# A macaron layer's hand-ordered kernel: a new order of steps, and most of the zero-filling moved behind the weights

## The chip, the cores and the metric

One Trainium2 chip, one of its cores. The metric is device microseconds of one execution of the kernel. The engines are TensorE (PE in the profile, its weight loads PEld), VectorE (DVE), ScalarE (ACT), GpSimd (POOL) and SyncE (SP), which issues most DMAs.

## The reference

The input x is 4 sequences of 512 tokens of width 128. Two halves of a mixture of experts stand around a Mamba layer, each with a residual:

```python
x = x + 0.5 * ffn(layernorm(x))      # 8 experts, two for each token, F = 512
x = x + mamba(layernorm(x))          # state of 16 for each of 256 channels
x = x + 0.5 * ffn(layernorm(x))      # same weights as the first
# ffn: scores = x @ gate.T; top two with masked softmax; for each expert e:
#      out += w_tok * ((silu(x @ w1[e].T) * (x @ w3[e].T)) @ w2[e].T)
# mamba: xz = x @ in_proj; u = silu(conv(xs)); dt, B, C from u @ x_proj
#      for t: h = h * exp(dt*A) + dt*u*B;  y = h . C
#      out = ((y + u*D) * silu(z)) @ out_proj
```

## The kernel before

The tokens lie in 16 tiles of 128. **The experts' part** runs in six groups of tiles (`GROUPS`): groups 0 to 2 are the first half (4, 4 and 8 tiles), groups 3 to 5 the second (8, 4 and 4). For a group the tokens are normalised (`stats` on DVE, `rstd` on POOL, `nmr` on DVE, `norm` on ACT), turned and multiplied with the gate on PE; DVE picks each token's two experts and its slot (`choose`, `place`, and `weigh` with `gate_exp` on ACT for the weights). A block takes `up_a` and `up_b` on PE (three products each, of x and w13 in two parts), `act` on ACT, `h` on DVE, `turn_h` on PE, `hT` on ACT, `down` on PE; after four blocks `evac` on ACT and `store`. POOL then gathers each token's two rows and DVE adds them (`combine`).

**The Mamba part** runs sequence by sequence (batches 0 to 3). Between `norm` and the scans lie `turn_mid`, `conv`, `x_dbl` and `dt_proj` on PE, the softplus steps `sp_exp`, `sp_ln` on ACT and `sp_one`, `sp_mask`, `sp_rest`, `sp_dt` on DVE, and `dtu` on POOL. Then come 16 states; for each PE spreads a row of B and of C, ACT makes `decay`, DVE makes `drive`, `scan` and `read` (the tile `prod`), and POOL adds to y (`y_add`). `gate_y`, `out_proj` and `out_add` close a batch. Group 3 needs batches 0 and 1, group 4 batch 2, group 5 batch 3.

**What sets the order.** `plan()` writes one list of steps for each engine: it replays `steps()`, with a duration written by hand for each step, and takes among the steps ready within `LOOK` the one with the best priority. A priority is the longest way to the end plus a number from the table `AHEAD`, which came from a search. Each engine runs its list in that order; a step that waits on a semaphore holds back all behind it on its engine. One PSUM bank, `scratch`, serves all small products in turn (`USE`).

**At the start** SP issues x of batch 0, the first four w13 pieces, the zeros (six DMAs over both `x_slots`), x of batches 1 to 3, the other four w13 pieces, w2, and eight late constants. ACT and DVE split w13 into two parts (`split_hi`, `split_lo`); the first `up_a` waits for all of them.

Of the kernel before, what the change touches and what calls it, by code (L numbers as in the profile page):

```python
# [76 lines left out]
ZERO_DMAS = 2 * -(-MOST_B // (2 * TILES))  # L77
SCRATCH_STAGES = ("turn", "gate", "rank", "turn_x", "turn_mid", "conv", "x_dbl", "dt_proj", "in_proj", "out_proj")
HOP = 0.1
SLOWED = 0.55  # L80
# [9 lines left out]
    ('turn_x', 0): -181, ('x_hi', 0): -6, ('x_lo', 0): 95, ('up_a', 0): -78, ('up_b', 0): -74, ('act', 0): 226,  # L90
    ('h', 0): -258, ('turn_h', 0): -50, ('hT', 0): 123, ('down', 0): -74, ('evac', 0): 45, ('store', 0): -40,
    ('gather', 0): 52, ('stats', 'ffn', 1): 42, ('rstd', 'ffn', 1): 122, ('nmr', 'ffn', 1): -428,
    ('norm', 'ffn', 1): 276, ('turn', 1): -41, ('xT', 1): 122, ('gate', 1): 224, ('score', 1): 1, ('choose', 1): -222,
    ('rank', 1): -12, ('place', 1): 20, ('regs', 1): -381, ('scatter', 1): 326, ('gate_exp', 1): 53,
    ('load_x', 1): 477, ('turn_x', 1): -484, ('x_hi', 1): -364, ('x_lo', 1): 291, ('up_a', 1): -1814, ('up_b', 1): -2,
    ('act', 1): -35, ('h', 1): 451, ('turn_h', 1): -1812, ('hT', 1): -40, ('down', 1): -64, ('evac', 1): -14,
    ('store', 1): 129, ('gather', 1): 25, ('rstd', 'ffn', 2): -64, ('norm', 'ffn', 2): 273, ('turn', 2): -802,
    ('xT', 2): -1, ('gate', 2): -750, ('rank', 2): -550, ('place', 2): -65, ('regs', 2): -10, ('scatter', 2): 29,
    ('weigh', 2): 103, ('gate_exp', 2): 68, ('load_x', 2): -67, ('turn_x', 2): -1767, ('x_hi', 2): 376,
    ('x_lo', 2): 390, ('up_a', 2): 65, ('up_b', 2): -50, ('act', 2): 302, ('h', 2): 994, ('turn_h', 2): 42,  # L100
    ('hT', 2): 113, ('down', 2): -47, ('evac', 2): 291, ('store', 2): 6, ('gather', 2): -155, ('combine', 2): -515,
    ('stats', 'ffn', 3): -10, ('nmr', 'ffn', 3): 104, ('norm', 'ffn', 3): 179, ('turn', 3): 221, ('xT', 3): 181,
    ('gate', 3): -167, ('score', 3): 78, ('choose', 3): -836, ('rank', 3): 30, ('place', 3): 87, ('regs', 3): 78,
    ('scatter', 3): -21, ('weigh', 3): -772, ('gate_exp', 3): -4, ('turn_x', 3): -181, ('x_hi', 3): 14,
    ('x_lo', 3): -84, ('up_a', 3): -203, ('up_b', 3): -332, ('act', 3): -3, ('h', 3): -124, ('turn_h', 3): -209,
    ('hT', 3): 6, ('down', 3): -290, ('evac', 3): 102, ('store', 3): 213, ('gather', 3): -25, ('combine', 3): 110,
    ('out', 0): 113, ('out', 1): 236, ('stats', 'ffn', 4): -327, ('rstd', 'ffn', 4): 5, ('nmr', 'ffn', 4): -121,
    ('norm', 'ffn', 4): -42, ('turn', 4): -169, ('xT', 4): -33, ('gate', 4): 91, ('score', 4): -109,
    ('choose', 4): 30, ('rank', 4): 160, ('place', 4): -9, ('regs', 4): -3, ('scatter', 4): -8, ('weigh', 4): 217,
    ('gate_exp', 4): 142, ('load_x', 4): 224, ('turn_x', 4): -400, ('x_hi', 4): -109, ('x_lo', 4): -79,  # L110
    ('up_a', 4): -553, ('up_b', 4): -335, ('act', 4): 5, ('h', 4): 76, ('turn_h', 4): -553, ('down', 4): -538,
    ('store', 4): -1, ('gather', 4): 8, ('combine', 4): -144, ('out', 2): 412, ('stats', 'ffn', 5): 42,
    ('rstd', 'ffn', 5): -16, ('nmr', 'ffn', 5): -9, ('norm', 'ffn', 5): 1, ('turn', 5): 42, ('xT', 5): 77,
    ('gate', 5): -307, ('score', 5): 404, ('choose', 5): 734, ('rank', 5): -455, ('place', 5): 148, ('regs', 5): 66,
# [25 lines left out]
    ('drive', 3): -200, ('decay', 3): -240, ('scan', 3): -149, ('C', 3): -364, ('read', 3): -156, ('y_add', 3): 118,  # L140
    ('out_proj', 3): -35, ('out_add', 3): -2,
}

# [1210 lines left out]
```

## Time and profile before

| | |
|---|---|
| median of 3 runs | 699.26 us (694.6, 699.54, 699.26) |
| the profiled execution | 699.67 us, its span 697.5 us |
| busy, of the span | PE 70%, DVE 74%, ACT 61%, POOL 44% |
| mean granted TensorE clock | 0.87 of full speed |
| DMA | 35.5 MB moved, mean 51 GB/s, 316 and 374 GB/s in the first two of 40 slices |

All times below are microseconds from the span's start. No engine is busy throughout, so the shares are read stretch by stretch.

### The profile page before, as it was taken

What the parts mean: (1) busy time and instruction counts of PE and PEld (TensorE: products, weight loads), DVE (VectorE), ACT (ScalarE), POOL (GpSimd) and SP (SyncE); (2) the same over time, 40 slices, a digit from 0 to 9 for tenths busy, and PEclk for the clock granted to TensorE, in tenths of its full rate; (3) what the DMA queues carried; (4) which work ended last, traced back from release to release, by engine and by line L of the source; (5) the groups of instructions that cost most, each with busy time, mean ns of one, the idle gap of its engine ahead of it and who ended that gap; (6) DMA issues with size and microseconds to landing.
All of it is one profiled execution on the core that took longest, in us unless ns stands there. A gap on an engine that the chain in (4) does not pass through costs nothing. (4 is left out here: it accounts for less than half of the span.)

```text
span 697.5 us, 8921 instructions
## 1 busy us (share of the span) xinstructions
PE 487.8 (70%) x2468; PEld 340.6 (49%) x2468; DVE 515.5 (74%) x791; ACT 428.0 (61%) x627; POOL 305.8 (44%) x226
## 2 busy tenths in 40 slices
PE   1069898956878988842553674167987889979990
PEld 1058786544656556620211341034666567767870
DVE  4725237169997889999999879999998999643311
ACT  4245646397876879875356645549886884443540
POOL 1513033613372424358833526863437447643004
PEclk9999999888998999975675766559999999999995
DMA  8921121110110000001000000120001111213101
GB/s 316 374 61 39 54 72 39 50 46 16 32 56 28 16 16 16 16 19 29 25 0 0 0 1 23 34 64 16 27 15 43 50 42 35 76 60 101 54 16 57
DMA packets 41021, 35.50 MB, mean 51 GB/s; under 512 B 3976, under 2 KB 35984, under 8 KB 40976
## 3 DMA queue, kind: packets, MB, share of 16 engines
q1 hardware_dynamic: 36880, 26.54, 11.8%
q0 software_dynamic: 4096, 8.40, 4.2%
q8 instruction: 24, 0.39, 0.2%
q14 instruction: 21, 0.17, 0.1%
HBM read 19.72 MB, written 15.20 MB: 50 GB/s over the span
## 5 line engine op out<-in xcount | busy, mean ns | idle before, releaser
L721 POOL TENSOR_TENSOR y<-y,prod 128x1024 f32<-128x1024 f32 x64 | 151.5, 2367 | 175.1 <-DVE prod L1291 151.6
L1282 DVE TENSOR_TENSOR_SCAN state<-decay,drive 128x1024 f32<-128x1024 f32 x64 | 146.2, 2284 | 8.8 <-DVE drive L1268 7.2
L1214 DVE TENSOR_TENSOR h<-act,ps_b 128x512 f32<-128x512 f32 x106 | 72.1, 680 | 98.5 <-PE ps_b L936 68.8
L970 PE MATMUL ps_d<-w_sb,hT 128*128 x848 | 117.9, 283 | 12.5 <-ACT hT L790 11.4
L970 PEld LDWEIGHTS ps_d<-w_sb,hT 128*128 128x128 f32 x848 | 109.6, 195 | 29.5 <-issue 24.7
L870 ACT ACTIVATE decay<-dt,a_neg 128x512 f32<-128x512 f32 (+1 forms) x128 | 86.0, 714 | 33.7 <-DVE state L1282 32.8
L705 POOL DMA_INDIRECT y_got<-y_slots,slot x64 | 62.5, 977 | 93.3 <-DMA y_slots<-y_sorted 76.8
L790 ACT ACTIVATE hT<-ps_t 128x512 f32<-128x512 f32 x106 | 63.1, 595 | 65.1 <-PE ps_t L958 56.0
L693 POOL DMA_INDIRECT x_slots<-normed,slot x64 | 65.6, 1025 | 74.0 <-DVE slot L1173 57.4
L784 ACT ACTIVATE act<-ps_a 128x512 f32<-128x512 f32 x106 | 63.3, 597 | 35.0 <-DVE h L1214 18.1
L1268 DVE TENSOR_TENSOR drive<-dtu,drive 128x1024 f32<-128x1024 f32 x64 | 78.2, 1222 | 4.2 <-PE drive L1014 4.0
L1291 DVE TENSOR_TENSOR prod<-state,ps_C 128x1024 f32<-128x1024 f32 x64 | 77.8, 1215 | 3.4 <-PE ps_C L1022 1.6
L958 PE MATMUL ps_t<-const,h 128*128 128x128 f32 x424 | 68.0, 284 | 6.8 <-DVE h L1214 3.2
L1014 PE MATMUL drive<-bc,pick_bf 96*128 96x512 bf16 x64 | 28.9, 452 | 55.7 <-DVE state L1282 55.7
L934 PE MATMUL ps_a<-w_hi,x_hi 128*128 x106 | 54.8, 517 | 17.0 <-ACT act L784 12.1
L958 PEld LDWEIGHTS ps_t<-const,h 128*128 128x128 f32 x424 | 49.6, 144 | 23.0 <-DVE h L1214 12.1
L1022 PE MATMUL ps_C<-bc,pick_bf 96*128 96x512 bf16 x64 | 28.3, 442 | 37.8 <-DVE prod L1291 31.8
L934 PE MATMUL ps_b<-w_hi,x_hi 128*128 x106 | 50.4, 475 | 6.2 <-issue 3.8
L870 ACT ACT_TABLE_LOAD x35 | 44.9, 1283 | 7.7 <-DVE state L1282 7.1
L1014 PEld LDWEIGHTS drive<-bc,pick_bf 96*128 96x128 bf16 x64 | 6.7, 104 | 77.2 <-issue 75.5
L935 PE MATMUL ps_a<-w_lo,x_hi 128*128 x106 | 43.9, 414 | 0.0
L936 PE MATMUL ps_a<-w_hi,x_lo 128*128 x106 | 43.8, 413 | 0.0
(128 smaller groups left out, 779.0 us busy)
## 6 DMA issues: line engine op xcount, KB each, us to landing
x_sorted<-x_slots SPq DMA_DIRECT2D x22, 256.0 KB, 2.7
y_slots<-y_sorted SPq DMA_DIRECT2D x22, 256.0 KB, 2.2
decay<-w SPq DMA_DIRECT2D x8, 512.0 KB, 7.6
x_slots<-y_got SPq DMA_DIRECT2D x4, 512.0 KB, 8.8
w_sb<-w SPq DMA_DIRECT2D x8, 256.0 KB, 8.6
x_sorted<-x_slots SPq DMA_DIRECT2D x6, 192.0 KB, 2.5
y_slots<-y_sorted SPq DMA_DIRECT2D x6, 192.0 KB, 2.0
res<-x SPq DMA_DIRECT2D x4, 256.0 KB, 10.4
```

The lines of the kernel that those rows point to most:

```text
L693: nc.gpsimd.indirect_dma_start(x_slots[n % 2][0:128 * blocks(n), :], bass.IndirectOffsetOnAxis(ap=slot[:, n % 2, k:k + 1], axis=0), normed ...
L721: nc.gpsimd.tensor_tensor(y[:, :, :], y[:, :, :], prod[:, n % 2], ALU.add).then_inc(y_added, 1)
L784: nc.scalar.activation(act[:, :], ps_a[:, :], ACT.Silu).then_inc(act_done, 1)
L790: nc.scalar.activation(hT[:, :], ps_t[:, :], ACT.Copy).then_inc(hT_done, 1)
L870: nc.scalar.activation(decay[:, n % RING_A, i * L + i:(i + 1) * L], dt[:, b % 2, i, i:], ACT.Exp, scale=a_neg[:, i, s:s + 1]).then_inc(dec ...
L934: nc.tensor.matmul(bank_[:, :], x_hi[:, m % 2, j, :], w_hi, start=True, stop=False)
L958: last = nc.tensor.transpose(tile(ps_t, f), h[:, q % 2, f * 128:(f + 1) * 128], eye)
L970: last = nc.tensor.matmul(tile(ps_d, j), hT[:, f * 128:(f + 1) * 128], w2_sb[:, bass.ds(e, 1), f, :], start=(f == 0), stop=(f == FC - 1))
L1214: TT(h[:, q % 2, :], act[:, :], ps_b[:, :], ALU.mult).then_inc(h_done, 1)
L1268: TT(drive[:, :, :], dtu[:, b % 2], ps_B.unsqueeze(1).broadcast_to([128, DH, L]), ALU.mult).then_inc(drive_done, 1)
L1282: nc.vector.tensor_tensor_scan(state_sb[:, :, :].rearrange("p i l -> p (i l)"), decay[:, n % RING_A, :], drive[:, :, :].rearrange("p i l - ...
L1291: TT(prod[:, n % 2], state_sb[:, :, :], ps_C[:, :].unsqueeze(1).broadcast_to([128, DH, L]), ALU.mult).then_inc(prod_done, 1)
```

## The change

The table `AHEAD` is replaced, and with it the whole order of steps. The planner's durations and rules change (a DVE step that shares a port with POOL now ends its own time after POOL's running step). SP fills only the first group's 15 blocks with zeros early, by two DMAs; x of batches 1 to 3 and the other four zero DMAs follow w2 and the constants. Group 0's scatter waits for the first zeros, groups 1 and 2 and the first gather for the rest (the zeros' source tile is the gather's target).

```diff
-ZERO_DMAS = 2 * -(-MOST_B // (2 * TILES))
+ZERO_FIRST = -(-blocks(0) // (2 * TILES))
+ZERO_REST = -(-MOST_B // (2 * TILES)) - (-(MOST_B - blocks(0)) // (2 * TILES))
 HOP = 0.1
-SLOWED = 0.55
 LOOK = 0.3
...
-    ('x_in', 1): -3, ('x_in', 2): 10, ('x_in', 3): 31, ('late_in',): 1, ('zero_in',): -32, ('w2_in',): -268,
...
+    ('x_in', 0): 21, ('x_in', 1): -182, ('x_in', 2): 243, ('x_in', 3): -63, ('zero_in',): 14, ('zero_rest',): -517,
...
-        op("in", 0.0, ("x_in", b), lag=4.5 + (24.5 + b) * (b > 0))
-    op("in", 0.0, ("late_in",), lag=36.0)
-    op("in", 0.0, ("zero_in",), lag=18.0)
-    op("in", 0.0, ("w2_in",), lag=30.0)
+        op("in", 0.0, ("x_in", b), lag=4.5 + (25.0 + b) * (b > 0))
+    op("in", 0.0, ("late_in",), lag=28.0)
+    op("in", 0.0, ("zero_in",), lag=14.0)
+    op("in", 0.0, ("zero_rest",), lag=33.0)
+    op("in", 0.0, ("w2_in",), lag=26.0)
...
-        op("DVE", 0.45 * nt, ("stats",) + key, *source)
-        op("POOL", 2.0, ("rstd",) + key, ("stats",) + key, alone=True)
+        op("DVE", 0.34 * nt, ("stats",) + key, *source)
+        op("POOL", 1.5, ("rstd",) + key, ("stats",) + key, alone=True)
...
         for k in range(nk):
-            op("POOL", 1.26, ("scatter", n, k), ("place", n, 5), k > 0 and ("scatter", n, k - 1), n < 2 and ("zero_in",),
+            op("POOL", 1.26, ("scatter", n, k), ("place", n, 5), k > 0 and ("scatter", n, k - 1), n == 0 and ("zero_in",),
+               n in (1, 2) and ("zero_rest",),
...
-    def beside(start, us, until):
-
-        return start + us / SLOWED if us <= (until - start) * SLOWED else start + us + (until - start) * (1 - SLOWED) if until > start else start + us
-
     def offer(s):
-        at[s] = max((end[a] + (HOP if ops[a][0] != ops[s][0] else 0.03 - ops[a][3]) for a in ops[s][2]), default=0.0)
+        at[s] = max((end[a] + (HOP if ops[a][0] != ops[s][0] or ops[s][0] == "DVE" else 0.03 - ops[a][3]) for a in ops[s][2]), default=0.0)
         can[ops[s][0]].append(s)
 
     def open_to(last, s):
...
-        return all(a in end or a == s or (level[a] < level[s] and open_to(a, s)) for a in ops[last][2])
+        return all(a in end or a == s or (not ops[a][6] and level[a] < level[s] and open_to(a, s)) for a in ops[last][2])
...
         if alone and e == "DVE":
-            stop = beside(start, us, port["POOL"])
-        if alone and e == "POOL" and port["DVE"] > start:
-            longer = beside(start, port["DVE"] - start, stop) - port["DVE"]
-            clock["DVE"] += longer
-            port["DVE"] += longer
+            stop = max(stop, port["POOL"] + us)
...
+            def zero(i, k0, k1, done):
+
+                n = 2 * TILES
+                for k in range(k0, k1, n):
+                    end = min(k + n, k1)
+                    flat = x_slots[i][128 * k:128 * end, :].rearrange("(p k) h -> p (k h)", p=128)
+                    sp.dma_start(flat, zeros[:, 0:(end - k) * H]).then_inc(done, 16)
...
                 if e == STAGING - 1:
                     sp.wait_ge(zeros_set, 1)
-                    n = 2 * TILES * H
-                    for i in range(2):
-                        flat = x_slots[i].rearrange("(p k) h -> p (k h)", p=128)
-                        for at in range(0, MOST_B * H, n):
-                            end = min(at + n, MOST_B * H)
-                            sp.dma_start(flat[:, at:end], zeros[:, 0:end - at]).then_inc(zeros_out, 16)
-                    for b in range(1, B):
-                        sp.dma_start(res[:, b * TILES:(b + 1) * TILES, :], xv[:, b * TILES:(b + 1) * TILES, :]).then_inc(x_in[b], 16)
+                    zero(0, 0, blocks(0), zeros_first)
                 if e == E - 1:
                     for i in range(E):
                         sp.dma_start(w2_sb[:, i], w2[:, i]).then_inc(w2_in, 16)
@@ -634,6 +632,10 @@
                                      (dt_w, dt_proj), (out_w, out_proj)):
                         at = (slice(None),) * len(dst.shape)
                         sp.dma_start(dst[at], src).then_inc(late_in, 16)
+                    for b in range(1, B):
+                        sp.dma_start(res[:, b * TILES:(b + 1) * TILES, :], xv[:, b * TILES:(b + 1) * TILES, :]).then_inc(x_in[b], 16)
+                    zero(1, 0, MOST_B, zeros_rest)
+                    zero(0, blocks(0), MOST_B, zeros_rest)
...
                 if k == 0:
                     pool.wait_ge(place_done, placed(n, 5))
-                    if n < 2:
-                        pool.wait_ge(zeros_out, 16 * ZERO_DMAS)
+                    if n == 0:
+                        pool.wait_ge(zeros_first, 16 * ZERO_FIRST)
+                    elif n <= 2:
+                        pool.wait_ge(zeros_rest, 16 * ZERO_REST)
                     if n >= 2:
...
+                if n == 0 and k == 0:
+                    pool.wait_ge(zeros_rest, 16 * ZERO_REST)```

Three places in the order. The first is **PE around the Mamba preparation of batch 0**; `scratch<-const,tok` is `turn_mid`, `scratch<-xm,conv_w` the convolution. Before:

```order
L934 MATMUL ps_b<-w_hi,x_hi 128x512
L935 REGISTER_ALU
L935 MATMUL ps_b<-w_lo,x_hi 128x512
L936 MATMUL ps_b<-w_hi,x_lo 128x512
L978 MATMUL scratch<-const,tok 128x128 x4
L917 TENSOR_LOAD expert_i
L987 MATMUL scratch<-xm,conv_w 128x512 x4
L928 ISA
L970 MATMUL ps_d<-w_sb,hT 128x128
```

The same place now:

```order
L976 MATMUL ps_d<-w_sb,hT 128x128
L984 MATMUL scratch<-const,tok 128x128 x4
L934 ISA
L940 MATMUL ps_a<-w_hi,x_hi 128x512
L941 REGISTER_ALU
L941 MATMUL ps_a<-w_lo,x_hi 128x512
L942 MATMUL ps_a<-w_hi,x_lo 128x512
L993 MATMUL scratch<-xm,conv_w 128x512 x4
L934 ISA
L940 MATMUL ps_b<-w_hi,x_hi 128x512
```

The register load of group 2 has left the place between the two and stands behind the first state's two small products now; half a block's up-projection is there instead. Ahead of this place, 17 instead of 15 blocks have had their up-projections when the first group's last `down` comes, and both turns, both gate products and the ranking of group 2 stand ahead of it too; they stood behind it.

The second is **DVE at the end of batch 1's scans**. Before, the preparation of batch 2 (`tok`, `bc`, `sp_one` and so on) begins two scans ahead of the last:

```order
L1282 SCALAR_TENSOR_TENSOR state<-decay,drive 128x1024
L1226 SCALAR_TENSOR_TENSOR res<-y_got,share,res 128x128 x4
L1291 TENSOR_TENSOR prod<-state,ps_C 128x1024
L1268 TENSOR_TENSOR drive<-dtu,drive 128x1024
L1232 TENSOR_TENSOR tok<-scratch,bc 96x512
L1282 SCALAR_TENSOR_TENSOR state<-decay,drive 128x1024
L1236 CAST bc<-tok 32x512
L1237 CAST bc<-tok 32x512
L1238 TENSOR_TENSOR bc<-tok,bc 32x512
L1291 TENSOR_TENSOR prod<-state,ps_C 128x1024
L1244 TENSOR_SCALAR sp_one<-dtu 128x512
L1268 TENSOR_TENSOR drive<-dtu,drive 128x1024
```

Now, from the last scan of batch 1 (the order's name for a scan is the one with `state`):

```order
L1288 SCALAR_TENSOR_TENSOR state<-decay,drive 128x1024
L1238 TENSOR_TENSOR tok<-scratch,bc 96x512
L1297 TENSOR_TENSOR prod<-state,ps_C 128x1024
L1242 CAST bc<-tok 32x512
L1243 CAST bc<-tok 32x512
L1244 TENSOR_TENSOR bc<-tok,bc 32x512
L1232 SCALAR_TENSOR_TENSOR res<-y_got,share,res 128x128 x4
L1303 TENSOR_TENSOR y<-y,silu_z 128x1024
L1250 TENSOR_SCALAR sp_one<-dtu 128x512
L1255 SCALAR_TENSOR_TENSOR sp_ln<-sp_one,sp_ln 128x512
L1259 TENSOR_TENSOR sp_one<-sp_one,dtu 128x512
L1264 TENSOR_TENSOR sp_ln<-sp_ln,sp_one 128x512
```

The preparation now begins behind the last scan, and the softplus steps, which ended ahead of the last `prod`, all stand between it and batch 2's first `drive`, with six other steps (a `combine`, `gate_y`, `out_add`, two `stats` and a `nmr`).

The third is **DVE at the start**, from the last step of group 0's weights to the first `x_lo`. Before:

```order
L1201 RECIPROCAL share<-share 128x2x4
L1060 TENSOR_TENSOR w_lo<-decay,w_hi 128x1024 x3
L1083 BN_STATS stats<-res 128x6 x4
L1086 BN_AGGR mv<-stats 128x2 x4
L1083 BN_STATS stats<-res 128x6 x8
L1086 BN_AGGR mv<-stats 128x2 x8
L1060 TENSOR_TENSOR w_lo<-decay,w_hi 128x1024
L1206 TENSOR_TENSOR x_lo<-scratch,x_hi 128x512
```

Now:

```order
L1207 RECIPROCAL share<-share 128x2x4
L1066 TENSOR_TENSOR w_lo<-decay,w_hi 128x1024 x2
L1074 TENSOR_TENSOR conv_w<-conv_w,prod 128x1024
L1070 TENSOR_SCALAR a_neg<-a_neg 128x32
L1066 TENSOR_TENSOR w_lo<-decay,w_hi 128x1024
L1089 BN_STATS stats<-res 128x6 x4
L1092 BN_AGGR mv<-stats 128x2 x4
L1089 BN_STATS stats<-res 128x6 x8
L1092 BN_AGGR mv<-stats 128x2 x8
L1098 SCALAR_TENSOR_TENSOR nmr<-mv,rstd 128x4
L1066 TENSOR_TENSOR w_lo<-decay,w_hi 128x1024
L1212 TENSOR_TENSOR x_lo<-scratch,x_hi 128x512
```

Two steps that need the late constants now stand ahead of the last two `w_lo`, and group 1's `nmr`, which needs POOL, ahead of the last. ACT has its own step on the constants (`a_neg`) between the sixth and the seventh `split_hi`.

## Rows read from the trace of the kernel before

**Rows 1.** Busy time by stretch: PE, PEld, DVE, ACT, POOL; clock, DMA share, GB/s

```profile
43.00:94.60 51.60, 48.53 (x301) 40.87 (x300) 18.88 (x54) 29.19 (x53) 7.80 (x8) 1.00 0.14 42
94.60:156.70 62.10, 51.82 (x258) 37.04 (x258) 30.77 (x82) 38.88 (x59) 27.02 (x28) 0.89 0.18 53
156.70:278.20 121.50, 101.09 (x499) 68.67 (x499) 108.27 (x108) 97.30 (x136) 49.02 (x28) 0.94 0.09 26
278.20:376.10 97.90, 50.21 (x173) 23.29 (x171) 93.71 (x101) 61.14 (x85) 57.55 (x37) 0.70 0.06 16
376.10:487.20 111.10, 60.14 (x193) 31.13 (x194) 102.19 (x126) 65.98 (x92) 58.23 (x39) 0.68 0.07 22
487.20:597.40 110.20, 94.26 (x547) 70.42 (x547) 104.12 (x131) 81.54 (x118) 58.96 (x36) 0.98 0.13 37
597.40:679.60 82.20, 76.01 (x482) 64.56 (x480) 32.18 (x94) 39.06 (x67) 23.79 (x25) 0.98 0.21 60
```

**Rows 2.** Costliest groups on DVE: busy, mean ns | idle before, who ended it

```profile
L1282 DVE TENSOR_TENSOR_SCAN state<-decay,drive 128x1024 f32<-128x1024 f32 x64 | 146.2, 2284 | 8.8 <-DVE drive L1268 7.2 <-issue 0.3 <-ACT decay L870 0.3
...
L1206 DVE TENSOR_TENSOR x_lo<-scratch,x_hi 128x512 fp32r<-128x512 f32 (+1 forms) x28 | 18.3, 653 | 20.2 <-ACT x_hi L777 20.2
```

**Rows 3.** The chain that ended last, PE in the last stage: start, duration

```profile
601.36 0.44 PE ps_t L958 x4
601.79 0.23 PE ps_a L934
...
603.20 0.89 PE ps_d L970 x8
...
605.66 1.05 PE scratch L900 x8
...
614.25 3.80 issue
```

**Rows 4.** Timeline of PE between batch 0's turn and its second convolution

```profile
116.85 0.60 PE L978 MATMUL scratch<-const,tok 128*128 128x128 f32 x4
120.68 6.45 PE L987 MATMUL scratch<-xm,conv_w 128*128 128x512 f32 x8 [3.23 <-issue]
...
127.91 3.70 PE L987 MATMUL scratch<-xm,conv_w 128*128 128x512 f32 x8
```

**Rows 5.** Timeline of ACT at 58, of PE at 63: a switch of table

```profile
58.41 1.28 ACT L770 ACT_TABLE_LOAD   x1
59.70 0.26 ACT L770 ACTIVATE gap<-gap 128x64 f32<-128x64 f32 x1
...
63.00 0.49 PE L934 MATMUL ps_a<-w_hi,x_hi 128*128 x1 [0.26 <-ACT act L784]
```

**Rows 6.** Timeline of DVE at batch 0's first scan

```profile
155.72 0.69 DVE L1214 TENSOR_TENSOR h<-act,ps_b 128x512 f32<-128x512 f32 x1 [1.53 <-PE ps_t L958]
```

**Rows 7.** Waits of DVE in batch 0's scans, 156.7 to 278.2: total, times, longest

```profile
DVE drive L1268 <- PE drive L1014: 4.0, 3, 2.5
DVE h L1214 <- issue: 3.7, 1, 3.7
DVE h L1214 <- PE ps_b L936: 1.5, 2, 1.3
```

**Rows 8.** Timeline of DVE at 421: group 3's first weight step

```profile
421.27 0.28 DVE L1190 SCALAR_TENSOR_TENSOR keep<-keep,gap 128x128 f32<-128x128 f32 x1
421.59 2.81 DVE L1191 TENSOR_TENSOR keep<-keep,hot 128x64 f32<-128x64 f32 x1
```

**Rows 9.** Timeline of DVE: the normalisations of batches 1 and 2

```profile
219.46 1.98 DVE L1092 SCALAR_TENSOR_TENSOR nmr<-mv,rstd 128x4 f32<-128x4 f32 x1
...
336.32 0.14 DVE L1092 SCALAR_TENSOR_TENSOR nmr<-mv,rstd 128x4 f32<-128x4 f32 x1
```

**Rows 10.** Timelines of ACT and DVE ahead of the first block

```profile
35.65 0.23 ACT L738 ACTIVATE a_neg<-a_neg 128x32 f32<-128x32 f32 x1 [7.88 <-DMA out_w<-out_proj]
...
40.66 0.69 DVE L1206 TENSOR_TENSOR x_lo<-scratch,x_hi 128x512 fp32r<-128x512 f32 x1 [8.41 <-ACT x_hi L777]
```

More of the change, by code:

```diff
@@ L90 @@
[L90 to L114, printed above, removed]
@@ L140 @@
[L140 to L141 removed]
+    ('x_in', 0): 21, ('x_in', 1): -182, ('x_in', 2): 243, ('x_in', 3): -63, ('zero_in',): 14, ('zero_rest',): -517,
+    ('w2_in',): -167, ('load_w',): -30, ('split_hi',): -165, ('split_lo',): -738, ('a_exp',): -68, ('a_neg',): -32,
+    ('conv_w',): 15, ('reset',): -998, ('stats', 'ffn', 0): 56, ('rstd', 'ffn', 0): 6, ('nmr', 'ffn', 0): -60,
@@ new lines @@
+    ('norm', 'ffn', 0): -431, ('turn', 0): -142, ('xT', 0): -86, ('gate', 0): -177, ('score', 0): -6,
+    ('choose', 0): -26, ('rank', 0): 23, ('place', 0): 10, ('regs', 0): -8, ('weigh', 0): -52, ('gate_exp', 0): 3,
+    ('load_x', 0): 5, ('turn_x', 0): 56, ('x_hi', 0): 105, ('x_lo', 0): -1067, ('up_a', 0): 2, ('up_b', 0): 14,
+    ('act', 0): -5, ('h', 0): -38, ('turn_h', 0): 6, ('hT', 0): 29, ('down', 0): -1, ('evac', 0): 13,
+    ('store', 0): -22, ('gather', 0): -377, ('combine', 0): 180, ('rstd', 'ffn', 1): -38, ('nmr', 'ffn', 1): -694,
@@ new lines @@
+    ('norm', 'ffn', 2): 86, ('turn', 2): 105, ('xT', 2): 199, ('gate', 2): 59, ('score', 2): 56, ('choose', 2): 98,
+    ('rank', 2): 63, ('place', 2): -14, ('regs', 2): -43, ('scatter', 2): -122, ('weigh', 2): -206,
+    ('gate_exp', 2): -467, ('load_x', 2): -96, ('turn_x', 2): 59, ('x_hi', 2): -274, ('x_lo', 2): 185,
+    ('up_a', 2): -379, ('up_b', 2): -27, ('act', 2): -297, ('h', 2): 394, ('turn_h', 2): -101, ('hT', 2): -143,
+    ('down', 2): -617, ('evac', 2): -129, ('store', 2): -4, ('gather', 2): 60, ('combine', 2): -132,
@@ new lines @@
+    ('stats', 'ffn', 3): 48, ('rstd', 'ffn', 3): -1, ('nmr', 'ffn', 3): -87, ('norm', 'ffn', 3): -39, ('gate', 3): 19,
+    ('choose', 3): 756, ('rank', 3): 64, ('place', 3): 756, ('regs', 3): -164, ('scatter', 3): 88,
+    ('weigh', 3): -1177, ('gate_exp', 3): 160, ('load_x', 3): -17, ('turn_x', 3): 48, ('x_hi', 3): -267,
+    ('x_lo', 3): 297, ('up_a', 3): 516, ('up_b', 3): 498, ('act', 3): 1365, ('h', 3): 289, ('turn_h', 3): 498,
+    ('hT', 3): 29, ('down', 3): 514, ('evac', 3): -546, ('store', 3): -51, ('gather', 3): -4, ('combine', 3): 19,
@@ new lines @@
+    ('down', 4): 28, ('evac', 4): -71, ('store', 4): 39, ('gather', 4): 114, ('combine', 4): -70, ('out', 2): 85,
+    ('stats', 'ffn', 5): 382, ('nmr', 'ffn', 5): 246, ('norm', 'ffn', 5): -74, ('turn', 5): -344, ('xT', 5): 464,
+    ('gate', 5): 277, ('score', 5): 195, ('choose', 5): 593, ('rank', 5): 119, ('place', 5): 178, ('regs', 5): -294,
+    ('scatter', 5): -73, ('weigh', 5): 118, ('gate_exp', 5): -47, ('load_x', 5): 53, ('turn_x', 5): -11,
+    ('x_hi', 5): 159, ('x_lo', 5): -180, ('up_a', 5): -11, ('up_b', 5): -11, ('act', 5): -43, ('h', 5): 37,
```

79 lines of the change are left out of this document (44 added, 35 removed).

## Prediction

> **What bounds the kernel now.** I read the busy time stretch by stretch first, cut where the first group's last `down` ends (94.6), where the first scan of each batch starts (156.7, 278.2, 376.1, 487.2), at the last `out_add` (597.4) and at the last `down` (679.6) [rows 1]. Three things limit in turn. From 43 to 94.6 it is PE: 48.53 busy of 51.60, group 0's 15 blocks and little else. From 94.6 to 156.7 no engine is full (PE 51.82 of 62.10, clock 0.89): that is one long chain, from the last `down` of group 0 by way of store, gather, combine and the Mamba preparation to the first scan. From 156.7 to 597.4 DVE is the bound, with 108.27 + 93.71 + 102.19 + 104.12 = 408.3 busy of 440.7, so 32.4 idle. From 597.4 to 679.6 it is PE again (76.01 of 82.20), and a fixed 17.9 follow (evacuation, store, eight gathers, combine, out).
>
> So three sums decide: how much later or earlier the first scan starts, how long DVE needs for the scans and what lies among them, and how much PE work is left at the last `out_add`. The sum is made against the profiled execution, 699.67 with a span of 697.5; that lies 0.4 above the median of the three runs, and the three spread over 4.9, so about 1% (7 us) is what a measurement of this kernel can tell from no change.
>
> **The start: zeros, x, constants.** The first block doesn't wait for the zeros or w13 but for the scatter and its reload: DVE stood idle 8.41 ahead of the first `x_lo` at 40.66 [rows 10]. Taking four zero DMAs and three of x out of the way of w13 therefore gains nothing by itself. The new waits matter more. ACT's step on the constants now stands ahead of two `split_hi`, DVE's two ahead of two `split_lo`, and x of batches 1 to 3 ahead of the last; behind them queue all splits and the first `up_a`. The constants landed at 35.65 [rows 10], behind all zeros and x; with seven transfers fewer ahead they land earlier, and even at 35.65 there are 5 us to 40.66, about what the steps queued behind need. SP's four later zero DMAs stand ahead of the first `load_x`, as other transfers did. I take 0, with 0 to +5 in the range.
>
> **The first group.** PE has more to do before the first group's last `down`: two blocks' up-projections, 12 products of 0.23 = 2.8; two turns of four transposes, 0.44 each by the row of `ps_t`, and two gate products of 1.05 [rows 3], 3.0; the second `turn_x` (four transposes) ahead of the first `up_a`, some 0.7 at the slow start. PE was full there, so nothing hides it: +6.5.
>
> **The chain to the first scan.** The register load of group 2 stood between `turn_mid` and the convolution. PE stood for 3.23 there, and the convolution behind it took 6.45, the second one 3.70 [rows 4]. The granted clock had fallen to its lower level, 1.2 GHz, after that stand. With the load moved behind the first state's products and half a block put in its place, 3.2 and 2.75 go: -6.0. Against that, PE has more foreign steps between `turn_mid` and `dt_proj`: four halves of an up-projection, a `turn_h` and a `down` before, five halves, two and two now, 4.1 and 6.2 by the prices of rows 3, so +2.1. And ACT has one more table load of 1.28 [rows 5] and an `act` of some 0.6 between the two softplus chains: +1.9. Ahead of the first scan, `h` of 0.69 and its wait of 1.53 [rows 6] now come before `drive` and not behind it: -2.2. Sum -4.2; as the load moves, PE stands elsewhere, ahead of `turn_h` of block 26, where ACT's softplus chain is late anyway. First scan: 6.5 - 4.2 = +2.3; bounds -2 (no PE loss) and +9 (the clock falls all the same, 2.75 twice, and the foreign steps twice).
>
> **The scans.** Two blocks more are done at the first scan, so DVE has two `h` of 0.69 [rows 6] and one `x_lo` of 0.65 [rows 2] fewer before the last `out_add`: -2.0. Group 3's weight steps move behind the last `read`. One of them took 2.81 beside POOL's running `y_add`, its neighbour 0.28 [rows 8]; the last `y_add` still runs when it starts now, so -1.5 of the 2.5; group 4's six short ones move behind the end, -1.0 by the same 0.28. `nmr` took 1.98 in one place and 0.14 in the other [rows 9], again with POOL busy or not; if some of these short steps now start when POOL is free, that is 0 to -5, and I take -1.5. `drive` followed at once by `scan` costs 0.2 and occurred 36 times (7.2) [rows 2]; the new order has some 16 fewer, but 17 more of `read` followed at once by `scan`, which waits for its own engine in the same way: 0.
>
> Most of the avoidable idle time lies in batch 0's scans: 4.0 for PE's small product behind blocks, 3.7 and 1.5 for `h` [rows 7]. PE was busy 101.09 of 121.5 there [rows 1]. Between the first small products of batch 0's second state and of batch 1 PE had 21 blocks' up-projections; it has 14 now, at 2.7 a block (six products, 0.44 and 0.89) some 19 less, spread over batches 1 and 2 where PE idles a third of the time or more. I take three quarters of the 9.2: -7; bounds 0 and -9.2.
>
> At the end of batch 1 stands the new wait. Before, batch 2's preparation began two scans ahead of the last, and DVE idled only 4.2 in that batch [rows 1]. Now nine DVE steps of batch 2, which wait on each other by way of ACT, stand between the last `read` and the first `drive`, with six unrelated steps for cover. Queued behind them are all scans of batch 2. Four table loads of 1.28 on ACT [rows 5] stand in that chain. I take +3, bounds 0 and +19 (below).
>
> Sum of the stretch: -2.0 - 1.5 - 1.0 - 1.5 - 7 + 3 = -10.0.
>
> **The last stage.** `down` of block 80 and `turn_h` of 81 are done before the last `out_proj`: -1.3 [rows 3]. The register load of group 5, 3.80 of PE [rows 3], is moved a few blocks but still stands in PE's row: 0. The weights of groups 3 and 4 bring four more table loads into this stage (seven for three). Where such a pair stood among group 0's blocks, PE lost 0.26 [rows 5]; I take +0.5, and 4 x 1.28 = +5.1 if nothing covers them. Sum -0.8.
>
> A load took 1.28 and the next ACTIVATE began 0.01 after its end [rows 5]. The Trainium skill (ScalarE: Activation LUTs, What ACT_TABLE_LOAD costs) gives 1283 ns for the load and another 1380 ns of drain, 2.66 us for each switch. This case's trace shows the first and not the second; by the page's figure the four loads would be 10.6, an estimate.
>
> **In all**: 2.3 - 10.0 - 0.8 = -8.5, so 691.2 against the profiled execution, and 691 is the forecast, 1.2% below the median. The whole order has nine table loads more (100 for 91), ten of them among batch 1's scans where ACT was busy 61.14 of 97.9 [rows 1]; they are hidden by that and cost nothing unless `decay` comes late.
>
> **Rivals.** First, **the waits come back elsewhere**: another order gives DVE its 32.4 idle in other places. For it speaks that only waits which the trace names can be argued away, and that a new order makes new ones that it can't show. Then -7 falls away: 691 + 7 = 698, no change. Second, **all batches run like batch 1**, where DVE idled 4.2 of 97.9 [rows 1]: over 440 that is 19, 13 less than now where I have counted 4 less: 691 - 9 = 682. Against it speaks that batches 0 and 3 carry the blocks. Third, the slower side: **batch 2's chain is exposed**. From `nmr` to the first scan batch 2 took 39.8 (336.3 to 376.1), hurried; batch 1, whose steps waited among others, 58.7 (219.5 to 278.2) [rows 1, 9]. The new order's DVE work between the same two points is about as long as the 39.8. Each us that the chain takes over that is added, and from some 51 on (3 + 8.5 over the 39.8) the kernel is slower than before by that alone; at batch 1's 58.7 it is 19 for my 3: 691 + 16 = 707. Fourth, **the last stage's table loads are not hidden**: 5.1 for 0.5, 696. For it speaks that each `act`, `h`, `turn_h`, `hT` is a chain with ACT twice in it; against it that ACT is busy 39.06 of 82.20 there [rows 1]. By the Trainium skill's 2.66 us for a switch (same page and section), an estimate, it would be 701.
>
> **Chances.** The forecast has 0.44, the waits that come back 0.27, the bigger gain 0.13, batch 2's chain 0.10, the table loads 0.06. Leaving out the third rival and the far end of the bounds of the start leaves 680 to 701. Faster by over 1% (below 692.3): seven tenths of the forecast's case, all of the bigger gain and a little of the first rival, 0.48. Slower (above 706.3): half of the third rival, and cases in which several small losses meet, 0.10. The rest is 0.42.
>
> **What would show it.** In the profile after, the first scan should start at about 159, with no stand of PE between `turn_mid` and a first convolution of some 3.7. DVE should wait under 5 in batch 0's scans for `drive` and `h`. Between the last `prod` of batch 1 and the next `drive` waits of DVE should sum to some 3. The last `out_add` should end near 590, and the time from there to the end should be 99 to 101. I am wrong if the first scan is past 165, if `split_hi` waits for the constants beyond 38, or if DVE's idle time in the scans is not below 27.

## The result, and the profile after

The changed kernel takes 690.54 us (median of 4 runs, 689.38 to 692.39), the kernel before 698.31 (4 runs, 694.6 to 699.54): ratio 0.990, 95% interval 0.9855 to 0.9945, so it is faster by about 1%. The forecast was 691.0. The profiled execution took 690.91, with a span of 688.9.

Busy time by stretch in the changed kernel, cut at the same events as [rows 1]: the first group's last `down`, the first scan of each batch, the start of the last `out_add`, the last `down`. Columns: start:end length, then PE, PEld, DVE, ACT, POOL; clock, DMA share, GB/s.

```profile
43.00:100.00 57.00, 53.71 (x351) 46.14 (x352) 25.43 (x85) 32.53 (x58) 7.82 (x8) 1.00 0.17 49
100.00:157.10 57.10, 52.14 (x277) 39.42 (x276) 26.25 (x59) 41.12 (x63) 27.20 (x28) 0.94 0.20 60
157.10:267.80 110.70, 79.13 (x333) 51.01 (x331) 102.61 (x100) 86.63 (x117) 47.02 (x28) 0.81 0.06 18
267.80:382.30 114.50, 69.28 (x290) 40.95 (x290) 108.58 (x127) 74.00 (x101) 62.41 (x41) 0.77 0.06 18
382.30:484.80 102.50, 55.97 (x161) 27.99 (x162) 91.52 (x99) 63.50 (x89) 56.43 (x35) 0.64 0.07 21
484.80:592.00 107.20, 95.98 (x576) 73.60 (x575) 104.61 (x133) 85.20 (x123) 56.47 (x36) 1.00 0.14 40
592.00:671.00 79.00, 73.54 (x468) 60.81 (x466) 33.03 (x101) 41.05 (x69) 24.62 (x26) 1.00 0.21 64
```

The first scan is where it was (157.1 for 156.7), although the first group ends 5.4 later. The scans up to the last `out_add` take 434.9 for 440.7, and the rest 96.9 for 100.1. Inside the scans the batches trade: batch 0's are 10.8 shorter, batch 1's 16.6 longer, batch 2's 8.6 and batch 3's 3.0 shorter. Blocks were moved from batch 0's scans into batch 1's (PE's busy time is 79.13 for 101.09 in the one and 69.28 for 50.21 in the other). DVE's busy time over the four is 407.3 for 408.3 and its idle time 27.6 for 32.4.

PE from batch 0's turn to its second convolution (start, duration):

```profile
121.82 0.60 PE L984 MATMUL scratch<-const,tok 128*128 128x128 f32 x4
122.18 0.47 PE L940 MATMUL ps_a<-w_hi,x_hi 128*128 x1
...
123.16 3.67 PE L993 MATMUL scratch<-xm,conv_w 128*128 128x512 f32 x8
126.27 0.80 PE L940 MATMUL ps_b<-w_hi,x_hi 128*128 x1
```

Against [rows 4]: no stand between turn and convolution, and 3.67 for 6.45.

Three groups of DVE in the scans (busy, mean ns | idle before, by whom). `res<-y_got,share,res` is the `combine`:

```profile
L1274 DVE TENSOR_TENSOR drive<-dtu,drive 128x1024 f32<-128x1024 f32 x63 | 77.1, 1224 | 8.8 <-PE drive L1020 8.8
L1220 DVE TENSOR_TENSOR h<-act,ps_b 128x512 f32<-128x512 f32 x54 | 36.4, 675 | 1.9 <-ACT act L790 1.1 <-issue 0.3
L1232 DVE SCALAR_TENSOR_TENSOR res<-y_got,share,res 128x128 f32<-128x128 f32 x28 | 18.3, 714 | 0.1
```

And the same groups before:

```profile
L1268 DVE TENSOR_TENSOR drive<-dtu,drive 128x1024 f32<-128x1024 f32 x63 | 77.0, 1222 | 4.1 <-PE drive L1014 4.0
L1214 DVE TENSOR_TENSOR h<-act,ps_b 128x512 f32<-128x512 f32 x56 | 37.8, 675 | 7.2 <-issue 4.3 <-PE ps_b L936 2.1 <-ACT act L784 0.6
L1226 DVE SCALAR_TENSOR_TENSOR res<-y_got,share,res 128x128 f32<-128x128 f32 x28 | 12.7, 513 | 0.0
```

Idle time ahead of `h` went (7.2 to 1.9), idle time ahead of `drive` came (4.1 to 8.8), and 28 `combine` instructions, the same work, cost 5.6 more. One place of that, first on DVE, then on POOL (start, duration):

```profile
181.26 0.67 DVE L1220 TENSOR_TENSOR h<-act,ps_b 128x512 f32<-128x512 f32 x1
181.84 5.31 DVE L1232 SCALAR_TENSOR_TENSOR res<-y_got,share,res 128x128 f32<-128x128 f32 x4
187.07 1.22 DVE L1274 TENSOR_TENSOR drive<-dtu,drive 128x1024 f32<-128x1024 f32 x1
```

```profile
181.71 5.02 POOL L727 TENSOR_TENSOR y<-y,prod 128x1024 f32<-128x1024 f32 x2
```

Four instructions that take some 0.3 each took 5.31, while POOL ran two queued `y_add`: two of the four took 2.4. In the changed kernel five of them took 2.33 to 2.44; in the kernel before two were long (2.97 and 2.46).

At the start, DVE ahead of the first block, against [rows 10]:

```profile
42.34 0.69 DVE L1212 TENSOR_TENSOR x_lo<-scratch,x_hi 128x512 fp32r<-128x512 f32 x1 [5.48 <-ACT x_hi L783]
```

The first `x_lo` starts 1.7 later than before in this pair of executions. In a second profiled execution of each (below) it starts at 40.78, and at 41.11 before.

### The profile page after: what moved, and what is told of

Same layout as the page of the kernel before. It is cut to its first block and busy times, and to the rows that moved or that the text cites. A ratio compares the mean times of both kernels' runs of the same rounds, so it can differ in the third digit from the quotient of the medians.

```text
span 688.9 us, 8931 instructions
## 1 busy us (share of the span) xinstructions
PE 484.1 (70%) x2468; PEld 343.3 (50%) x2468; DVE 517.0 (75%) x791; ACT 437.9 (64%) x636; POOL 306.2 (44%) x226
## 5 line engine op out<-in xcount | busy, mean ns | idle before, releaser
L727 POOL TENSOR_TENSOR y<-y,prod 128x1024 f32<-128x1024 f32 x64 | 151.8, 2372 | 161.4 <-DVE prod L1297 142.7
L1288 DVE TENSOR_TENSOR_SCAN state<-decay,drive 128x1024 f32<-128x1024 f32 x64 | 146.2, 2284 | 8.1 <-DVE drive L1274 3.6
L1220 DVE TENSOR_TENSOR h<-act,ps_b 128x512 f32<-128x512 f32 x106 | 72.2, 681 | 82.3 <-PE ps_b L942 40.3
L976 PE MATMUL ps_d<-w_sb,hT 128*128 x848 | 117.4, 282 | 7.1 <-ACT hT L796 6.0
L976 PEld LDWEIGHTS ps_d<-w_sb,hT 128*128 128x128 f32 x848 | 108.1, 195 | 19.8 <-issue 16.0
L697 POOL DMA_INDIRECT x_slots<-normed,slot x64 | 64.9, 1013 | 62.8 <-DVE slot L1179 46.3
L790 ACT ACTIVATE act<-ps_a 128x512 f32<-128x512 f32 x106 | 63.3, 597 | 36.3 <-PE ps_a L942 24.5
L1274 DVE TENSOR_TENSOR drive<-dtu,drive 128x1024 f32<-128x1024 f32 x64 | 78.3, 1224 | 10.3 <-PE drive L1020 8.8
L1297 DVE TENSOR_TENSOR prod<-state,ps_C 128x1024 f32<-128x1024 f32 x64 | 77.8, 1216 | 1.8
L1020 PE MATMUL drive<-bc,pick_bf 96*128 96x512 bf16 x64 | 29.0, 453 | 58.0 <-DVE state L1288 50.9
L964 PEld LDWEIGHTS ps_t<-const,h 128*128 128x128 f32 x424 | 51.9, 146 | 23.5 <-issue 8.2
L940 PE MATMUL ps_a<-w_hi,x_hi 128*128 x106 | 54.2, 511 | 8.0 <-ACT act L790 5.2
L940 PE MATMUL ps_b<-w_hi,x_hi 128*128 x106 | 50.9, 480 | 1.8 <-DVE h L1220 1.6
L1020 PEld LDWEIGHTS drive<-bc,pick_bf 96*128 96x128 bf16 x64 | 6.8, 107 | 80.5 <-issue 75.9
L790 ACT ACT_TABLE_LOAD x33 | 42.3, 1283 | 4.0 <-DVE h L1220 3.3
L942 PE MATMUL ps_a<-w_hi,x_lo 128*128 x106 | 44.0, 415 | 0.0
```

Source lines behind the costliest of these rows:

```text
L697: nc.gpsimd.indirect_dma_start(x_slots[n % 2][0:128 * blocks(n), :], bass.IndirectOffsetOnAxis(ap=slot[:, n % 2, k:k + 1], axis=0), normed ...
L727: nc.gpsimd.tensor_tensor(y[:, :, :], y[:, :, :], prod[:, n % 2], ALU.add).then_inc(y_added, 1)
L790: nc.scalar.activation(act[:, :], ps_a[:, :], ACT.Silu).then_inc(act_done, 1)
L940: nc.tensor.matmul(bank_[:, :], x_hi[:, m % 2, j, :], w_hi, start=True, stop=False)
L964: last = nc.tensor.transpose(tile(ps_t, f), h[:, q % 2, f * 128:(f + 1) * 128], eye)
L976: last = nc.tensor.matmul(tile(ps_d, j), hT[:, f * 128:(f + 1) * 128], w2_sb[:, bass.ds(e, 1), f, :], start=(f == 0), stop=(f == FC - 1))
```

## The experiments

The theory was that the order of steps makes the whole gain and the moved transfers only delay the start. The first four runs test that and its terms. Ratios are to the kernel before, with their 95% intervals in brackets.

**The new order with the old transfers.**

```diff
                     zero(0, 0, blocks(0), zeros_first)
+                    zero(0, blocks(0), MOST_B, zeros_rest)
+                    zero(1, 0, MOST_B, zeros_rest)
+                    for b in range(1, B):
+                        sp.dma_start(res[:, b * TILES:(b + 1) * TILES, :], xv[:, b * TILES:(b + 1) * TILES, :]).then_inc(x_in[b], 16)
...
-                    for b in range(1, B):
-                        sp.dma_start(res[:, b * TILES:(b + 1) * TILES, :], xv[:, b * TILES:(b + 1) * TILES, :]).then_inc(x_in[b], 16)
-                    zero(1, 0, MOST_B, zeros_rest)
-                    zero(0, blocks(0), MOST_B, zeros_rest)
```

> The new order of steps, with all zeros and x(1) to x(3) issued early again, as before the change. Theory (the order alone makes the gain, the moved transfers only delay the start): the first up-projection starts at 41.6 instead of 43.9, as in the kernel before, and the time is 688.5 (686 to 692), at most 2 faster than the changed kernel; the constants land late again, near 35.6, and if ACT and DVE, which have their steps on them ahead of the last splits, are held by that, the start is no better than 44 and the time 691 to 693. Rival (the transfers make the gain, since w13 and the constants come earlier): most of the 8 us is lost, 696 to 699.

Measured: 690.78 (689.68 to 691.98), ratio 0.990 [0.9877, 0.9922]: the changed kernel's time. ACT at the constants:

```profile
36.08 0.23 ACT L744 ACTIVATE a_neg<-a_neg 128x32 f32<-128x32 f32 x1 [10.52 <-DMA out_w<-out_proj]
36.21 1.99 ACT L740 ACTIVATE w_hi<-decay 128x1024 fp32r<-128x1024 f32 x2
```

The constants are late again, ACT stands 10.52 for them with two `split_hi` behind, and the first `x_lo` starts at 43.0. So the gain isn't the transfers'; and in the new order, which puts the steps on the constants ahead of the last splits, early zeros cost no less than late ones do (the first `x_lo` starts at 42.34 and 40.78 in two executions of the changed kernel).

**The old order with the new transfers.** The table, the costs and the planner are those of before, the SP code and the waits on zeros those of the changed kernel.

> The old order of steps, with the new order of transfers: only the first group's zeros early, w2, constants, x(1) to x(3) and the other zeros behind. Theory (the order alone): 698 to 702, the old time and up to 2 more because the scatter of group 0 again lands some 1.7 later behind the queued zeros. Rival (the transfers): 690 to 694.

Measured: 699.34 (694.7 to 700.51, 12 runs), ratio 1.0015 [0.9993, 1.0036]. The transfers give nothing by themselves: it is the new order that makes the gain.

**The register load put back ahead of the convolution.**

```diff
     ORDER = plan()[0]
+    move("PE", [("regs", 2)], ("conv", 0, 0))
```

(`move(engine, steps, s)` takes steps out of an engine's row and puts them ahead of `s`.)

> The changed kernel with one step moved back: PE's register load of group 2 stands between batch 0's turn and the first convolution again. Theory (the stand of PE there lengthened the chain by itself and by the fall of the granted clock behind it): PE stands about 3.2 there, the first convolution takes some 6.4 instead of 3.7 and shows half clock, the first scan starts at 162 to 163 instead of 157.1, and the time is 694 to 697. Rival A (the stand costs only its own 3.2, the clock stays up because more blocks surround it): first scan at 160, time 692 to 694. Rival B (the chain's end is set by ACT's softplus steps or by POOL's gathers, and the stand is covered): no change, 689 to 692.

Measured: 692.18 (690.2 to 693.13), ratio 0.9917 [0.9892, 0.9941]. PE there:

```profile
121.49 0.60 PE L993 MATMUL scratch<-const,tok 128*128 128x128 f32 x4
121.85 0.47 PE L949 MATMUL ps_a<-w_hi,x_hi 128*128 x1
122.16 0.39 PE L950 MATMUL ps_a<-w_lo,x_hi 128*128 x1
122.39 0.40 PE L951 MATMUL ps_a<-w_hi,x_lo 128*128 x1
...
124.39 3.67 PE L1002 MATMUL scratch<-xm,conv_w 128*128 128x512 f32 x8 [1.59 <-issue]
```

The stand is 1.59, not 3.2 (three products now lie between turn and load), the clock stays at 1.00, and the first scan starts at 158.3, later by 1.2. From the first group's last `down` to the first scan it is 58.6, for 57.0 in each of the eight other profiled executions of the new order, so a stand of 1.59 costs 1.6 there. Time and interval are too close to the changed kernel's to call a difference. The theory's price of 5 to 6 falls, for the load in this place; the old stand of 3.2 did not come back, so this run doesn't price it.

**The kernel before once more**, to see its convolution in another execution.

> The kernel before, unchanged, for another profiled execution of it. Its runs spread over 5 us while the changed kernel's spread over 3. Theory (the granted clock at batch 0's first convolution falls in some executions and not in others, behind the same stand of PE of 3.2): where the convolution takes 3.7 and not 6.45, the first scan starts 2 to 4 earlier against the first group's last down and the execution takes 694 to 697; where it takes 6.45, 698 to 700. Rival (the convolution is slow in every execution of this order of transfers): 6.45 again, and the spread comes from elsewhere.

Measured: the profiled execution took 695.24, the ten runs have a median of 698.98. PE:

```profile
117.13 0.60 PE L978 MATMUL scratch<-const,tok 128*128 128x128 f32 x4
120.96 3.67 PE L987 MATMUL scratch<-xm,conv_w 128*128 128x512 f32 x8 [3.22 <-issue]
```

The same stand as in [rows 4], 3.22, and behind it a convolution at the full 2.4 GHz. The busy time within that convolution, first in the execution that the prediction read, then here (the granted clock is the third number from the end, 0.50 and 1.00):

```profile
121.00:124.60 3.60, 3.60 (x5) 1.50 (x5) 0.69 (x1) 0.06 (x1) 2.69 (x4) 0.50 0.17 55
```

```profile
121.00:124.60 3.60, 3.60 (x10) 1.68 (x11) 0.69 (x1) 0.34 (x1) 2.69 (x4) 1.00 0.14 43
```

The old order with the new transfers shows the fast convolution too: 3.23 and 3.67. From the end of the first group's last `down` (where PE begins the next step) to the first scan these two took 59.2 each (94.8 to 154.0 here), the execution that the prediction read 62.2 (94.5 to 156.7). So 3.0 of that stretch isn't in every execution of the old order: one of three profiled ones had it. All nine profiled executions of the new order have a first convolution of 3.67. Executions of the old order at a mean clock of 0.877 to 0.882 took mostly 694 to 698, those at 0.868 to 0.872 took 698.4 to 700.5. Whether the latter lost their time at this convolution isn't shown.

**Three combines moved off `y_add`.**

```diff
+    move("DVE", [("combine", 1, 0, 0)], ("scan", 0, 4))
+    move("DVE", [("combine", 2, 0, 0)], ("scan", 1, 10))
+    move("DVE", [("combine", 2, 1, 0)], ("read", 1, 14))
```

> The changed kernel with three combines (of group 1, and two of group 2) one DVE step or two earlier in DVE's row, at places where POOL issues gathers or is idle and runs no y_add. In the changed kernel five of their instructions took 2.33 to 2.44 instead of 0.34, each until POOL's running y_add ended. Theory (an instruction of this form on DVE stands until POOL's tensor operation is over, and the new order put three more of them there than the old): all 28 take 0.34 to 0.40 between the first scan and the last out_add, DVE's busy time there falls by 10, and the time by 5 to 10, to 681 to 686. Rival (the long ones only move the waiting: y_add, POOL's backlog or PE's products are late next): busy falls and idle rises by as much, 688 to 691.

Measured: 686.09 (685.0 to 687.09), ratio 0.9832 [0.9809, 0.9855], just above the theory's range. The group:

```profile
L1243 DVE SCALAR_TENSOR_TENSOR res<-y_got,share,res 128x128 f32<-128x128 f32 x28 | 11.3, 464 | 0.1
```

7.0 less than 18.3. Two instructions still stood (2.45 and 1.60, of the two second combines, which weren't moved), and `sp_one` of batch 3 now stood for 2.58 where it hadn't before. Between the same two events DVE's busy time fell by 5.2 (402.1 for 407.3), the scans by 4.7 (430.2 for 434.9) and the time by 4.4: most of what DVE doesn't stand is paid back.

**Four more steps moved off `y_add`**, behind the scan that follows the read.

```diff
+    move("DVE", [("combine", 1, 0, 1), ("stats", "mid", 1)], ("h", 33))
+    move("DVE", [("sp_one", 1, 1)], ("h", 35))
+    move("DVE", [("combine", 2, 0, 1)], ("stats", "mid", 2))
+    move("DVE", [("sp_one", 3, 0)], ("sp_mask", 3, 0))
```

> The kernel with the three combines moved ahead, and four more steps of DVE moved from behind a read to behind the scan after it, where y_add should be over: the other combine of group 1 with the statistics behind it, the second combine of group 2, and sp_one of batch 1 and of batch 3, which stood for 2.15, 1.3, 1.12 and 2.18 over their shortest. Theory (each stand is paid in full by DVE, which bounds the scans): these four stands are gone, DVE's busy time from the first scan to the last out_add falls by some 6 more, the time from 686.1 to 680 to 683. Rival (the later steps lengthen the chains that hang on them, batch 1's and 2's preparation, or POOL's rstd now blocks y_add): 685 to 689.

Measured: 682.61 (681.35 to 684.1), ratio 0.9785 [0.9755, 0.9816]. Scans and last stage of the changed kernel, then of this one:

```profile
157.10:592.00 434.90, 300.37 (x1357) 193.54 (x1356) 407.32 (x456) 309.33 (x427) 222.32 (x137) 0.81 0.08 24
592.00:688.90 96.90, 73.59 (x468) 60.81 (x466) 35.31 (x109) 41.55 (x70) 32.19 (x34) 0.91 0.21 62
```

```profile
157.10:584.00 426.90, 299.70 (x1353) 192.19 (x1351) 396.93 (x457) 309.09 (x426) 222.22 (x137) 0.81 0.09 25
584.00:682.10 98.10, 75.01 (x468) 62.30 (x466) 35.32 (x109) 41.51 (x70) 31.98 (x34) 0.90 0.21 61
```

DVE's busy time in the scans falls by 10.4 in all and the scans by 8.0; idle time takes 2.4 back. One of the moves gave nothing, as the rival had it: behind the later combine of group 1, batch 0's scans took 107.6, against 107.1 without that move, and a wait had come in its place:

```profile
184.70 1.22 DVE L1312 TENSOR_TENSOR prod<-state,ps_C 128x1024 f32<-128x1024 f32 x1 [0.70 <-POOL y L742]
188.73 0.69 DVE L1235 TENSOR_TENSOR h<-act,ps_b 128x512 f32<-128x512 f32 x1 [2.80 <-ACT act L805]
```

**The later zeros behind the second reload.**

```diff
-                    zero(1, 0, MOST_B, zeros_rest)
-                    zero(0, blocks(0), MOST_B, zeros_rest)
...
                 sp.dma_start(x_sorted[:, m % 2, 0:width(m), :], rows[:, at:at + width(m), :]).then_inc(x_sorted_in[m % 2], 16)
+                if m == 1:
+                    zero(1, 0, MOST_B, zeros_rest)
+                    zero(0, blocks(0), MOST_B, zeros_rest)
```

> The changed kernel with the later zeros queued behind the second reload of sorted x on SP instead of ahead of the first. Theory (the queued zeros delay the first group's scatter, and so its reload and the first block, by about 1.7): the scatter's last row lands near 36, the first x_lo starts at 40 to 40.8 instead of 42.3, the first up-projection near 42, and the time is 688 to 690. Rival (the scatter's landing is set by POOL's issues alone, or x_lo is then held by the last split): x_lo at 41.5 to 42.5 and 690 to 692, no change.

Measured: 686.74 (685.35 to 688.13), ratio 0.9846 [0.9814, 0.9878], better than the theory's range. SP's queue and POOL's last scatter in the changed kernel and then here:

```profile
24.05 1.91 SPq L636 DMA_DIRECT2D res<-x  x3
26.00 4.90 SPq L615 DMA_DIRECT2D x_slots<-y_got  x4
37.66 6.99 SPq L647 DMA_DIRECT2D x_sorted<-x_slots  x4
33.16 0.96 POOL L697 DMA_INDIRECT x_slots<-normed,slot  x1 [0.30 <-issue]
```

```profile
23.64 1.80 SPq L636 DMA_DIRECT2D res<-x  x3
34.58 0.92 SPq L645 DMA_DIRECT2D x_sorted<-x_slots  x2
35.54 2.62 SPq L615 DMA_DIRECT2D x_slots<-y_got  x4
32.33 0.96 POOL L698 DMA_INDIRECT x_slots<-normed,slot  x1 [0.31 <-issue]
```

POOL ends its last scatter issue at 34.12 in the first and at 33.29 in the second; the reload, which waits for the scatter to land, goes out 3.5 and 1.3 later. The first `x_lo` starts at 39.20, the first scan at 155.0; the scans take 433.2 and the last stage 96.6. So the queued zeros did delay the scatter's landing, by some 2.2: in the six profiled executions of the new order with these transfers the reload went out 3.5 to 4.4 after the last issue, in the two with the zeros behind it 1.3. In the kernel before, whose first scatter waits until all zeros have landed, it was 1.6 (34.35 to 36.00).

**The weights of groups 3 and 4 back among the scans.**

```diff
+    move("DVE", [("weigh", 3, 0)], ("read", 3, 10))
+    move("DVE", [("weigh", 3, 1), ("weigh", 3, 2), ("weigh", 3, 3), ("weigh", 4, 0)], ("read", 3, 12))
+    move("DVE", [("weigh", 4, 1), ("weigh", 4, 2), ("weigh", 4, 3)], ("read", 3, 14))
+    move("ACT", [("gate_exp", 3)], ("decay", 3, 13, 1))
+    move("ACT", [("gate_exp", 4)], ("decay", 3, 15, 1))
```

> The changed kernel with the weight steps of groups 3 and 4 among the last scans of batch 3, ahead of reads, and their exponentials on ACT next to decays, where the exponential's table is loaded anyway. Theory (the table loads in the last stage are hidden, as forecast with 0.5 for four of them): four loads of 1.28 fewer, the stretch from the last out_add to the end falls from 96.9 by 0.5 to 1.5, while the scans' stretch grows by up to 2.5 for the steps moved into it: 690 to 693. Rival (the loads lie on the chain of act, h, turn_h and hT and are paid): the last stretch falls by 4 to 5, and the time to 686 to 689.

Measured: 693.35 (691.62 to 695.66, 12 runs), ratio 0.9939 [0.9917, 0.996], just above the theory's range.

```profile
158.10:595.50 437.40, 299.82 (x1350) 192.24 (x1350) 408.19 (x462) 306.43 (x425) 221.85 (x137) 0.80 0.08 24
595.50:692.60 97.10, 73.71 (x470) 61.19 (x468) 34.61 (x102) 38.84 (x67) 31.94 (x34) 0.93 0.21 62
```

The last stage takes 97.1 for 96.9, so without these loads it is no shorter; in the other executions of the new order it took 96.6 to 98.5. Only two of the four loads lay in this stage (at 600.34 and 604.28), the other two just ahead of it (586.80, 588.51). The scans take 437.4 for 434.9. DVE's busy time there grows by 0.9, in which `sp_one` of batch 3 now stands for 2.58 and `keep` no longer for 2.08; the rest is idle time.

**Both gains together**, and the changed kernel beside it on the same chip.

> The two edits that gained by themselves, together: the seven steps of DVE moved off y_add, and the later zeros queued behind the second reload. They act in different stretches (the scans, and the start ahead of them). Theory (both are on the path that sets the end): the gains add, 690.5 less 7.9 less 3.8 = 678.8, range 677 to 681. Rival (with the start 2 to 3 earlier or the scans shorter, another chain is late, that of batch 1's or 2's preparation): 681 to 684.

> The changed kernel itself, beside the one with both edits on the same chip, for a closer base: 689.5 to 691.5.

Measured: 680.63 (679.46 to 681.4), ratio to before 0.9765 [0.9732, 0.9799], and 689.68 (686.86 to 691.01), ratio 0.9899 [0.9867, 0.9932]. The first scan starts at 154.0, the scans take 426.7, the last stage 97.9. The gains nearly add: 9.05 below the changed kernel, for 11.7 as the sum of the two single gains. In this profiled execution of the changed kernel the reload went out at 36.25 and not 37.66, so some of the single gain at the start was a matter of the execution compared with. This version beats both kernels.

## Why the prediction came out

The total was right and most of its terms weren't. The start and the scans were forecast too low by 1.7 and 4.2, the first group, the chain and the last stage too high by 2.6, 1.0 and 2.4; that these errors cancel to 0.1 is luck. The third column has the pair that the prediction was made against, the fourth a second profiled execution of each kernel: the kernel before once more (span 693.0) and the changed kernel beside both gains (684.8), on different chips.

| term | forecast | measured | measured again |
|---|---|---|---|
| start | 0 | +1.7 | -0.3 |
| first group's last `down` | +6.5 | +3.9 | +4.2 |
| chain to the first scan | -4.2 | -5.2 | -2.2 |
| scans to the last `out_add` | -10.0 | -5.8 | -6.4 |
| last stage | -0.8 | -3.2 | -3.5 |
| sum | -8.5 | -8.6 | -8.2 |

**The start** failed in the step that took SP's later zeros for harmless "as other transfers did". The new waits on constants and x, which I thought mattered more, didn't bind: DVE's row still ended in a wait for the scatter (5.48 ahead of `x_lo`). The landing came some 2.2 later for these zeros, but POOL's issues ended earlier in some executions, and the first `x_lo` started anywhere from 40.8 to 42.3. With the zeros behind the reload it started at 39.2 in both runs.

**The first group** costs 3.9 (42.34 to 100.1, for 40.66 to 94.5), 2.6 less than forecast. The second `turn_x` took 0.6 of the 0.7; from the first product to the last `down` it is 56.2 for 52.9. PE idled there as long as before (3.2 and 3.1), and the trace has the 12 more products and the two more turns and gate products; but PE's busy time rose by 3.2 and not by 5.8, since the others took less on average (transposes of `turn_h` 273 ns for 290, the first products of a block 502 for 515). Why they did stays open. In four of the nine profiled executions of the new order the group took about 1 longer than that.

**The chain** was right in size partly by luck. Of the -5.2, 3.0 goes with the slow convolution of the execution that the prediction read; two others of the old order had the same stand and one of 3.67. In the new order it took 3.67 all nine times, so the change may spare the old order the longer convolution, but how often that came isn't known, and the -2.75 can't be counted in full. Against the two with 3.67 the chain falls from 59.2 to 57.0, by 2.2; the forecast without its clock term is -1.5. The -3.2 for the stand wasn't tested by itself, since the load put back stood for 1.59 only.

**The scans.** The forecast split into DVE's work (-6.0) and its waits (-4.0). The waits came to -4.8. The waits for `h` went, as expected, though no run moves the blocks alone, so that they went with the blocks is argued from the trace. The third rival didn't come: from batch 1's last `read` to batch 2's first `drive` DVE waited 1.0, for a PE product. Work came to -1.0. Fewer blocks gave -1.9 (forecast -2.0), the weight steps some -2.0 (-2.5), `nmr` -3.9 (-1.5, bounds 0 to -5): 4.7 before and 0.8 after. The missing term is `combine`, +5.6; the rest, +1.2, is spread over small groups. I had seen in [rows 8, 9] that short DVE steps stand beside POOL's `y_add` and argued that moved ones may escape it, but didn't ask which other steps of that kind the order puts there. It is the largest single loss in the scans: moving such steps away gained 4.4 and then 3.5. One of the prediction's signs of being wrong, DVE's idle time in the scans not below 27, came up (27.6; 25.1 in the second execution). That bound didn't fit the forecast itself, whose 4 of 32.4 leaves 28.4.

**The last stage** was under-sized: besides a `down` and a `turn_h`, most of a first half of an up-projection is done at the last `out_add` (23 of its first products follow before, 22 after), so about -2 instead of -1.3; and the register load, which I left at 3.80, stood for 2.41 in its new place. The table loads were forecast at +0.5 for four more in this stage; two more came, and undoing them gave nothing that shows.

Of the rivals, the first ("the waits come back elsewhere") was half true: idle time ahead of `drive` rose by 4.7 while that ahead of `h` fell by 5.3. The fourth, the table loads paid in full, isn't borne out by the run with the weights early: the last stage didn't fall.

## What to carry to other kernels

When an order of steps is changed, list every short instruction whose time depends on what another engine does at that moment, and look up for each where the new order puts it: here DVE's instructions took 15.2 over their shortest (counting those that took over 0.5 more) in the kernel before, 16.4 in the changed one, and 5.6 with seven steps moved. Read a stretch's price from more than one execution where a clock or a queue is in it. A transfer that nobody waits for still costs what an awaited transfer behind it lands later, here one on another engine's queue.
